# A layer's eviction by column halves, tile 1's transposes sooner, and the gathers dealt out anew

### What is the reference?

```python
e = jnp.stack([tbl_0[ids[:, 0]], ..., tbl_31[ids[:, 31]]], axis=1)      # 512 x 32 x 16
x0 = xk = e
for W in (W0, W1, W2):                        # 32 x 32 x 64, then 32 x 64 x 64 twice
    xk = relu(einsum('bmd,bhd,mhk->bkd', x0, xk, W))
    outs.append(sum(xk, axis=2))
z = concatenate(outs, axis=1)                 # 512 x 192
h = concatenate([z, dense_ctx], axis=1)
h = maximum(h @ W_top1 + b_top1, 0.0)
h = maximum(h @ W_top2 + b_top2, 0.0)
y = h @ W_top3
```

### What was edited?

- `GATHERS`: eleven gathers of tile 2 are issued after segment (1, 0), and the other 53 in portions of 11 or 10 after each (1, p) and 2 or 3 after each (2, p), up to p = 4. Before, they were 4 after (2, 0) and 15 after each of (1, 1) to (1, 4).
- ScalarE's eviction to `x_ps` signals after each column half, and VectorE makes the first product of (1, 0) and of every (2, p) in two column halves, each behind its half of the eviction.
- TensorE transposes tile 1 in the middle of (1, 0) instead of (2, 0), and ScalarE copies and stores it ahead of the eviction of (1, 0), not behind that of (0, 1).

```diff
-GATHERS = {(2, 0): 4, (1, 1): 15, (1, 2): 15, (1, 3): 15, (1, 4): 15}
+GATHERS = {(1, 0): 11, (2, 0): 3, (1, 1): 11, (2, 1): 2, (1, 2): 11, (2, 2): 3, (1, 3): 10, (2, 3): 3, (1, 4): 10}
@@ layer_units
-                dve.wait_ge(x_ready, source.spreads)
+                at_once = (layer, p) != (1, 0) and layer == 1 or lo > 0
+                if at_once:
+                    dve.wait_ge(x_ready, 2 * source.spreads)
...
-                    dve.tensor_tensor(out=z[:, unit.index % ZR, :, :],
-                                      in0=x_ps[:, source.spread, None, :].broadcast_to([P, UNIT, PC]),
-                                      in1=ring[:, slot, :, :], op=ALU.mult).then_inc(z_made, 1)
+                    for c in range(2) if n == 0 and not at_once else ():
+                        cols = slice(CH * c, CH * (c + 1))
+                        dve.wait_ge(x_ready, 2 * source.spreads - 1 + c)
+                        op = dve.tensor_tensor(out=z[:, unit.index % ZR, :, cols],
+                                               in0=x_ps[:, source.spread, None, cols].broadcast_to([P, UNIT, CH]),
+                                               in1=ring[:, slot, :, cols], op=ALU.mult)
+                    if n > 0 or at_once:
+                        op = dve.tensor_tensor(out=z[:, unit.index % ZR, :, :],
+                                               in0=x_ps[:, source.spread, None, :].broadcast_to([P, UNIT, PC]),
+                                               in1=ring[:, slot, :, :], op=ALU.mult)
+                    op.then_inc(z_made, 1)
@@ spread
-                for dst, done in ((x_ps, x_ready), (xdup, xdup_ready))[0:1 + to_pool]:
+                for c in range(2):
+                    for half in range(2):
+                        op = act.activation(x_ps[HID * half:HID * (half + 1), place, CH * c:CH * (c + 1)],
+                                            y_ps[HID * c:HID * (c + 1), bank, :], ACT.Relu)
+                    op.then_inc(x_ready, 1)
+                if to_pool:
                     for c in range(2):
                         for half in range(2):
-                            op = act.activation(dst[HID * half:HID * (half + 1), place, CH * c:CH * (c + 1)],
+                            op = act.activation(xdup[HID * half:HID * (half + 1), place, CH * c:CH * (c + 1)],
                                                 y_ps[HID * c:HID * (c + 1), bank, :], ACT.Relu)
-                    op.then_inc(done, 1)
+                    op.then_inc(xdup_ready, 1)
@@ ScalarE's program
             for p in range(PAIRS - 2):
                 t = p // 2
+                if p == 0:
+                    copy_x0(1)
+                    store_x0(1)
                 evac(1, p)
...
-                if p % 2 == 0:
+                if p % 2 == 0 and t > 0:
                     copy_x0(t + 1)
                     store_x0(t + 1)
                 evac(2, p)
@@ TensorE's program
-                    job(1, 0, middle={1: lambda: turn_by_unit(6), 3: lambda: turn_by_unit(7)})
+                    job(1, 0, middle={1: lambda: turn_by_unit(6), 3: lambda: turn_by_unit(7), 6: lambda: transposes(1)})
                     job(0, 1)
-                    job(2, 0, middle={2: lambda: transposes(1)})
+                    job(2, 0)
```

### What does the profiler show before the change?

How to read it: one execution, slowest core, us unless ns; L and a number is a source line. 1 busy time by engine, 2 the same in 40 slices (tenths; PEclk the granted TensorE clock), 3 DMA queues, 4 the chain that set the end, 5 groups by cost and what they waited for, 6 DMA issues and landing times.

```text
span 384.8 us, 4528 instructions
## 1 busy us (share of the span) xinstructions
PE 340.3 (88%) x1774; PEld 142.9 (37%) x1774; DVE 299.2 (78%) x160; ACT 106.7 (28%) x207; POOL 290.3 (75%) x159
## 2 busy tenths in 40 slices
PE   5757868989996499999997799979998999998997
PEld 5747523323331123533342234423342335332445
DVE  6951249889977978879959999798479998995810
ACT  0002232265007200461038002631074006505102
POOL 6777887219988898889887998799437974499840
PEclk9996999999999989999999999989999999999999
DMA  6795999999599999994899999983999999900000
GB/s 151 196 265 143 245 253 259 260 237 260 166 254 250 245 253 255 247 239 130 204 244 246 245 247 247 246 205 95 260 258 256 260 260 258 254 13 3 0 2 0
DMA packets 42009, 78.03 MB, mean 203 GB/s; under 512 B 16227, under 2 KB 24688, under 8 KB 41922
## 3 DMA queue, kind: packets, MB, share of 16 engines
q1 hardware_dynamic: 23962, 71.44, 75.1%
q10 hardware_dynamic: 14346, 5.36, 5.4%
q0 software_dynamic: 3680, 0.95, 2.2%
HBM read 75.56 MB, written 5.35 MB: 210 GB/s over the span
## 4 chain that ended last, share of the span: by engine, by line
PE 41%; POOL 25%; issue 11%; DMA 7%; DVE 6%; SPq 4%; ACTq 3%; ACT 2%; POOLq 0%; DVEq 0%
PE y_ps L639 34%; POOL emb L374 14%; POOL pz L397 11%; DMA ring<-x_dram 5%; DVE z L442 5%; ACTq L568 2%; PE m_ps L726 2%; DMA w_b<-in_L_rec_W 2%; DVE z L424 1%; ACT x_ps L511 1%; SPq L303 1%; PE m_ps L717 1%; PE x_ps L659 1%; SPq L314 1%; PE m_ps L701 1%
## 5 line engine op out<-in xcount | busy, mean ns | idle before, releaser
L442 DVE TENSOR_TENSOR z<-x_ps,ring 128x2048 f32<-128x2048 f32 x92 | 204.7, 2282 | 23.7 <-PE y_ps L639 12.1
L397 POOL TENSOR_TENSOR pz<-xdup,ring 128x2048 f32<-128x2048 f32 x36 | 163.0, 4557 | 44.5 <-ACT xdup L511 35.8
L639 PE MATMUL y_ps<-z,wl 128*64 128x512 f32 x736 | 169.4, 597 | 11.9 <-DVE z L442 10.6
L374 POOL DMA_INDIRECT emb<-in_tbl,idx x115 | 126.5, 1100 | 35.6 <-issue 32.8
L639 PEld LDWEIGHTS y_ps<-z,wl 128*64 128x64 f32 x736 | 51.4, 138 | 117.2 <-issue 102.8
L639 PE MATMUL y_ps<-pz,wl 128*64 128x512 f32 x288 | 71.1, 616 | 10.3 <-POOL pz L397 10.3
L424 DVE TENSOR_TENSOR z<-left,ring 128x2048 f32<-128x2048 f32 (+1 forms) x24 | 50.3, 2123 | 28.7 <-DMA ring<-x_dram 12.3
L511 ACT ACTIVATE x_ps<-y_ps 64x512 f32<-64x512 f32 x64 | 36.5, 570 | 93.9 <-PE y_ps L639 93.3
L639 PE MATMUL y_ps<-z,w0s 128*64 128x512 f32 x160 | 36.7, 598 | 5.6 <-DVE z L424 5.6
L639 PEld LDWEIGHTS y_ps<-pz,wl 128*64 128x64 f32 x288 | 20.5, 140 | 54.3 <-issue 35.2
L522 ACT ACTIVATE xs<-y_ps 128x512 f32<-128x512 f32 x24 | 14.3, 598 | 77.5 <-PE y_ps L639 77.1
(11 more groups left out here) (58 smaller groups left out, 121.6 us busy)
## 6 DMA issues: line engine op xcount, KB each, us to landing
ring<-x_dram SPq DMA_DIRECT2D x122, 512.0 KB, 16.1
left<-x_dram SPq DMA_DIRECT2D x7, 512.0 KB, 12.4
x_dram<-x0t ACTq DMA_DIRECT2D x8, 256.0 KB
emb<-in_tbl,idx POOLq DMA_INDIRECT x115
w_h<-in_L_rec_W ACTq DMA_DIRECT2D x2, 512.0 KB, 12.4
wl<-w_h SPq DMA_DIRECT2D x4, 256.0 KB
wt<-in_W_top SPq DMA_DIRECT2D x2, 384.0 KB
w_h<-in_L_rec_W ACTq DMA_DIRECT2D x2, 336.0 KB, 15.1
```

Of the source, the lines that this page charges most:

```text
L374: pool.indirect_dma_start(out=emb[:, tile % 2, DIM * t:DIM * (t + 1)], out_offset=None, in_=tables[t], in_offset=bass.IndirectOffsetOnAxis ...
L397: pool.tensor_tensor(out=pz[:, unit.index % PZR, :, :], in0=xdup[:, source.spread, None, :].broadcast_to([P, UNIT, PC]), in1=ring[:, slot, ...
L442: dve.tensor_tensor(out=z[:, unit.index % ZR, :, :], in0=x_ps[:, source.spread, None, :].broadcast_to([P, UNIT, PC]), in1=ring[:, slot, :, ...
L639: op = pe.matmul(y_ps[HID * c:HID * (c + 1), bank, :], weights, products[:, CH * c:CH * (c + 1)], start=start, stop=stop)
```

### How long did it take before?

| | before |
|---|---|
| time, median of 3 | 386.98 us (386.93 to 389.03) |
| the profiled execution | 386.63 us |
| its span | 384.8 us |
| TensorE matmul busy | 340.3 us (88%) |
| VectorE busy | 299.2 us (78%) |
| GpSimd busy | 290.3 us (75%) |
| ScalarE busy | 106.7 us (28%) |
| chain that ended last | TensorE 41%, GpSimd 25%, issue 11%, DMA 7%, VectorE 6% |
| gathers on that chain (line 374) | 14% |
| GB/s moved, 86.6 to 115.4 us, slices of 9.6 us | 260, 166, 250 |
| GB/s moved, 163.5 to 192.4 us | 247, 239, 130 (then 204) |
| GB/s moved, 250 to 279 us | 205, 95, 260 |

### What was expected?

The prediction took GpSimd to bound the kernel from 108 to 290 us, ring loads close behind. Gains of 6 + 2.5 + 1 = 9.5 us, less 1 for contention, gave 8.5 us: 378.5 us, range 371.5 to 384.

### Faster or slower?

Run time went down by 3.0%.

The kernel is faster: it takes 0.970 of the time before, with a 95% interval of 0.962 to 0.977. It took 375.35 and 378.32 us, against 386.93 to 390.74 us for four runs of the kernel before. Two other runs, at 384.26 and 384.74 us, fell into a slower state that comes and goes with any kernel, and such runs are left out of every time, mean and ratio given here. In a later set of runs the same kernel took 374.26, 378.55 and 378.83 us against 383.80, 385.67 and 386.26 us, a ratio of 0.977 (0.962 to 0.992). The profiled execution took 375.35 us, with a span of 373.5 us against 384.8 us.

A forecast was written before the change was run, and what follows sets the result against it.

The forecast's parts named there:

- That GpSimd bounds the stretch from 108 to 290 us: From 108 to 290 us: four GpSimd products and fifteen gathers fill the roughly 40 us of a pair; ring loads close behind.
- That the eleven gathers just fit into the idle 14.5 us: Before 85.3 us: eleven gathers, 13.7 us, move into the 14.5 us for which GpSimd idles and just fit.
- That tile 1's loads could start about 12 us sooner: Loads issued from 102.4 us, held by tile 1's store: its copy moves from 91 to about 78 us, freeing them sooner.
- the dip to 166 GB/s: DMA dip tied to tile 1's late loads: worth 4 to 5 us of transfers, and should close.
- About 6 us by 135 us: At the product of 135.3 us: five gathers fewer ahead of GpSimd, 6.2 us, and sooner tile 1 loads, together about 6 us.
- 6.4 us later, of which the DMA lets 2.5 through: Waits and slow groups at 216 and 255 us: 6.4 us freed, of which nearly full DMA lets perhaps 2.5 through.
- 1.1 us once from the halved eviction: Start of (1, 0): 1.1 us gained once, little later because TensorE then waits for the freeing of the bank.
- The rival, that the ring loads set the pace and the time stays near 385 us: Ring loads at about 255 GB/s set the pace, saved gathers become data waits: about 385 us; chance 0.13 for within 1%.
- 1 us for contention: Deduction of 1 us from the summed gain of 9.5 us, for contention.

### Why was the prediction right, and where it was wrong?

**The main cause.** GpSimd had too much to issue between 85 and 255 us, and eleven of its gathers now stand in 14.5 us in which it had nothing to do. With the new table of gathers alone, on the kernel before, the time was 377.8 us as the mean of two runs, against 387.4 us for the kernel before beside it; with everything of the change but that table it was 386.99 us, a ratio of 1.000. The forecast of 378.5 us named this cause, and the kernel after took 375.35 and 378.32 us.

**That GpSimd bounds the stretch from 108 to 290 us: right up to 255 us.** A segment is named (layer, pair) here. Four products (4.55 us each) and fifteen gathers (0.94 us and 0.30 us of issue) come to 36.8 us, which the prediction took as filling the roughly 40 us of a pair. The rest was in a few slow gathers: GpSimd had no idle time but that of issue from 130.7 to 211.3 us, and two or three gathers of each fifteen took 1.5 to 2.9 us. The matmuls on GpSimd's products waited 10.3 us in all before and 1.7 us after. Behind the last gathers, at 250 us, GpSimd set the pace no longer, and the kernel after wins nothing more from 259 us on. What counts is the number of gathers ahead of a product since GpSimd was last idle. With eleven early and the rest in blocks of 12 or 13, the kernel kept 7.4 of 9.6 us by the means of three and two runs; with 64 gathers after 85 us dealt out evenly, it kept none (ratio 1.002), since 64 stood ahead of the product of (2, 4) as before. Dealing them out only moves the waits: TensorE waited 3.8, 0.7, 3.7 and 1.9 us for the four first products.

**That the eleven gathers just fit into the idle 14.5 us: right.** They ended at 86.3 us, with one of them taking 3.0 us, and the product that stood at 85.3 us began at 86.3.

**That tile 1's loads could start about 12 us sooner: wrong, and the step that failed most clearly.** The prediction took it that the loads waited for the store and that the store would land sooner by as much as it was issued sooner. The first half is right, the second is not. The store was issued at 77.3 instead of 91.7 us and the loads started at 101.5 instead of 101.8. In four other executions with the early store, issued at 77.5 to 80.0 us, they started at 96.1, 98.8, 101.9 and 102.4 us: at best 5.7 us sooner, and never 12. The DMA issues of two stretches of the kernel after (KB each, us from issue to landing) show the same store twice, for tile 1 and for tile 2:

```profile
x_dram<-x0t ACTq DMA_DIRECT2D x2, 256.0 KB, 19.6
...
x_dram<-x0t ACTq DMA_DIRECT2D x1, 16.0 KB, 23.2
```

```profile
x_dram<-x0t ACTq DMA_DIRECT2D x2, 256.0 KB, 3.8
...
x_dram<-x0t ACTq DMA_DIRECT2D x1, 16.0 KB, 2.7
```

The first pair of lines is tile 1's store, issued at 77.3 us with about six loads of 512 KB in flight and four more issued at 83.9 to 86.7 us; the second is tile 2's, issued at 173.5 us, when the last load had been issued by 164.4 us. Until the loads of tile 1 could start, 24.2 us after the store's issue, the loads' queue moved 5.15 MB, ten loads' worth. In the kernel before the store went out later, met 1.54 MB of loads and was through in 10.1 us; with those ten loads held back it met 0.25 MB and was through in 5.2 us. So the store was paced by the loads beside it. From 76 to 106 us the store's queue moved 0.54 MB in 1104 packets, and the loads' queue 6.24 MB in 1714 packets, 3.6 KB each.

The Trainium skill, "DMA: Bandwidth & Descriptors", section "Queues, rings and completion order", says that each DMA engine takes turns between the queues it has work for, a packet at a time. By that rule, as an estimate from it and these counts, 1104 small packets would let 1104 load packets by, 4.0 MB or 17 us at the 231 GB/s of the stretch. The 19.6 us of the larger transfers agree with it; that the engines take exact turns, or that the profile counts packets as the page does, is not shown by any run here. A store that waited for all the loads issued before it was through would fit the times about as well.

The prediction also put the dip to 166 GB/s at 4 to 5 us of transfers and expected it to close. A slice of 9.6 us at 166 instead of 255 GB/s is worth 3.4 us, and it did not close: the slice there now moves 204 GB/s, since SyncE still issues nothing from 87.3 to 101.5 us.

**"About 6 us by 135 us": the size was nearly right, for part of the wrong reasons.** The lead was 4.1 us when the product of (2, 1) was ready and 5.4 us at the group behind it. The waits of layer 0 for the ring, from 115 to 123 us, which the sooner loads were to remove, stayed at 1.5, 1.3 and 1.3 us. They did not block the gain, because TensorE had idled for 3.7 us behind them for GpSimd: that slack, not the ring, was the last to end. The 3.2 us for the group after the wait, now 1.9 us, did the rest. The two executions in which tile 1's loads did start sooner, at 96.1 and 98.8 us, say the same: TensorE waited no longer in layer 0 of pair 2, and then waited 4.9 and 3.8 us for GpSimd.

**"6.4 us later, of which the DMA lets 2.5 through": mis-sized.** All of it came. The lead grew from 5.4 to 11.6 us between (2, 1) and (2, 4), by 6.2 us, though not by the terms named: 7.6 us were won, 0.6 of them at (2, 2), which the prediction left out, and 1.4 us were given back at 198 to 205 us, where VectorE waited for ring loads. The prediction read DMA engines that are busy for nine tenths in most slices as a bound. They had room in the dips, which the kernel after uses: slices of 130, 95 and 166 GB/s before became 185, 194 and 204, and the mean over the span rose from 203 to 209 GB/s. (In the table of the profile before, the row with the 130 GB/s starts at 153.9 us, with 247; and the third value of the first row of GB/s is 254, not 250.) Here, engines that were full between the dips still let the whole be shorter.

**"1.1 us once from the halved eviction": right where it was read, but nothing of it belonged in the sum.** VectorE's first product of (1, 0) began 1.24 us sooner (55.23 against 56.47 us), and TensorE's work led by 1.17 us at 60 us (59.67 against 60.84). By layer 0 of pair 1 the lead was 0.2 us (80.06 against 80.25): the transposes of tile 1 now stand inside (1, 0), where TensorE spends 0.63 us on them and waits 0.20 us. At 85.7 us TensorE still waited 1.19 us for ScalarE's last copy, `xs`, as it did before (1.18 us), and the halves do not touch that one. With the old table of gathers, this part and the early transposes gave 386.99 us, a ratio of 1.000.

**The rival, that the ring loads set the pace and the time stays near 385 us: refuted as to the time, with a grain of truth.** It would have let the waits for VectorE and the ring grow by what GpSimd gave up. Layer 0's products waited for the ring 16.8 us in all on VectorE, against 12.3 us before, so 4.5 us did turn into waits for data; but the matmuls behind them waited only 1.0 us more (6.6 against 5.6 us). The 1.4 us given back near 200 us are of this kind, and the prediction's 1 us for contention was about their size.

**The sum.** Predicted 6 + 2.5 + 1 - 1 = 8.5 us. On TensorE's timeline it was 5.4 us by 138 us, 6.2 us net behind it and nothing to speak of from the halved eviction, 11.6 us, of a span shorter by 11.3. In the page's groups it was 8.6 us fewer waits for GpSimd's products and 2.9 us of faster matmuls on them. The forecast was a little low because it discounted the later waits for a DMA bound that hardly bound; that its first term came out near 6 us, though the sooner loads it counted on never came, was partly luck.

### What carries over to other kernels?

Count what an engine with a fixed rate has to issue since it was last idle, up to each product that another engine waits for: work moved into an idle stretch shortens all waits behind it, and work dealt out more evenly within a full stretch only moves them. A transfer of many small packets that is issued behind a deep queue of large ones may land only when that queue has nearly drained: here 14.4 us sooner at issue were 0.3 us at landing, and it landed early only with the loads held back. Whether holding them back shortens the kernel was not settled. Before discounting a gain for a shared resource that looks full, look for the slices in which it is not.

### What did the runs show of the hardware?

- The same 528 KB store landed 19.6 us (its two large transfers) to 23.2 us (the small one) after its issue with about six loads of 512 KB in flight and four more issued behind it, 2.7 to 3.8 us after it with the loads drained, and was through in 5.2 us with those ten loads held back.
- TensorE's granted clock fell after two of the three waits that the change removed. The busy time of engines by stretch, in the kernel before, from each wait's end over the group behind it:

```profile
core 0: us, PE busy (x) PEld busy (x) DVE busy (x) ACT busy (x) POOL busy (x), PEclk, DMA share, GB/s
...
135.30:138.30 3.00, 2.98 (x8) 0.87 (x10) 3.00 (x2) 0.00 (x0) 3.00 (x1) 0.59 1.03 249
...
215.90:217.70 1.80, 1.80 (x10) 0.66 (x12) 1.80 (x1) 0.00 (x0) 1.80 (x1) 1.00 1.06 244
255.40:258.80 3.40, 3.39 (x8) 1.00 (x10) 3.40 (x3) 0.00 (x0) 3.40 (x1) 0.51 0.75 194
```

  After idling 3.7 and 2.3 us it ran at a mean of 0.59 and 0.51 of full speed, mostly or all at the lower level of 1.2 GHz; after idling 2.5 us at 216 us it stayed at 1.00 (2.4 GHz). With the halved eviction and the early transposes but the old gathers, it stayed at 1.00 even after idling 3.2 us at 258 us. So the length of the one wait does not decide it. Eight matmuls took 3.2 and 3.6 us instead of 1.9, so removing a wait of 2.3 us won 3.9 us here.
- A gather kept GpSimd busy for 0.94 us as a rule, 1.25 us with its issue, but now and then for 1.5 to 5.1 us (5.07 us at 151.2 us in the kernel after), in stretches where the ring loads were running. What holds it up was not tried.
